# Graph 1's aggregate in three float32r passes, behind its convolution, and another order of the opening

### What does this kernel compute?

```python
h = relu(bn(conv1d(xc, conv1_w, 0)))                  # 1 tap
h = bn(conv1d(h, conv2_w, 8))                         # 17 taps
x_conv = relu(h + xc)
s = x @ w_se.T + b_se
A = exp(-dist(s, s)) * mask
msg = relu(x @ w_msg.T + b_msg)
x_nmp = einsum('bnm,bmd->bnd', A, msg)                # the aggregate
y = x + gru([x_conv, x_nmp], x)                       # r, z and n gates
x = layernorm(y)
z = x @ W.T + bW                                      # attention over the edges
att = softmax(where(adj > 0, leaky(ai + aj), -9e15))
out = layernorm(x + att @ z)
```

### What was edited?

The dummy products of `stay_warm` go. In the shared taps of graph 0, four instead of two even taps are plain float32 products, and they come behind the summed taps of each part; the turn of the distance terms moves between the third and the fourth part. The bias product of the attention constant moves from `turn_W` to the opening. The shift of x moves from VectorE to ScalarE, the low part of x of graph 0 from GpSimd to VectorE. For graph 1, ScalarE and VectorE split `msg` and `AT` into high and low parts, the aggregate is made of twelve float32r products in place of four float32 ones, and it stands behind `conv2_odd` and not ahead of it.

```diff
-        PLAIN_EVEN = 2
+        PLAIN_EVEN = 4
...
# ScalarE
+            def shift_x(g):
+                act.wait_ge(x_loaded[g], 16)
+                act.wait_ge(bn_ready, 1)
+                if g:
+                    act.wait_ge(s["x_shared_done"], g)
+                act.activation(x_shifted[:], xT[:, g, :], ACT.Identity,
+                               bias=bn_shift[:, 1:2]).then_inc(s["x_shifted_done"], 1)
...
-                act.activation(msg[:], msg_raw[:, :, 0:D], ACT.Relu).then_inc(s["msg_done"], 1)
+                act.activation(msg_high[:] if g else msg[:], msg_raw[:, :, 0:D], ACT.Relu).then_inc(s["msg_done"], 1)
+            def masked_high(c):
+                act.wait_ge(s[f"AT_done{c}"], G)
+                act.activation(AT_high[:, c, :], AT[:, c, :], ACT.Copy).then_inc(s[f"AT_high_done{c}"], 1)
...
             h_difference_high(0)
+            shift_x(0)
             weights_high("far")
...
             gate_weights_high()
+            shift_x(1)
             conv_relu(0)
...
             exp_dist(1, 2)
+            masked_high(0)
+            masked_high(1)
             exp_dist(1, 3)
             hidden_n(1)
+            masked_high(2)
+            masked_high(3)
             leaky(0, 0)
             leaky(0, 1)
             leaky(0, 2)
             leaky(0, 3)
-            aggregate_out(1)
             exp_scores(0, 0)
             exp_scores(0, 1)
             exp_scores(0, 2)
+            conv_relu(1)
             exp_scores(0, 3)
-            conv_relu(1)
+            aggregate_out(1)
...
# VectorE
+            def message_low():
+                dve.wait_ge(s["msg_done"], G)
+                dve.scalar_tensor_tensor(out=msg_low[:], in0=msg_raw[:, :, 0:D], scalar=0.0, in1=msg_high[:].bitcast(F32),
+                                         op0=ALU.max, op1=ALU.subtract).then_inc(s["msg_low_done"], 1)
+            def masked_low(c):
+                dve.wait_ge(s[f"AT_high_done{c}"], 1)
+                dve.tensor_tensor(AT_low[:, c, :], AT[:, c, :], AT_high[:, c, :].bitcast(F32),
+                                  ALU.subtract).then_inc(s[f"AT_low_done{c}"], 1)
...
             distance_terms(0)
+            fold_att_const()
+            x_low(0)
             sum_taps(2)
             sum_taps(3)
             h_difference_low(0)
+            weights_low("far")
             weights_low("near")
-            weights_low("far")
             messages(1, 0)
-            shift_x(0)
             shared_sum(0)
...
             distance_terms(1)
-            shift_x(1)
+            conv_sum_up(0)
             edge_mask(0, 3)
             edge_mask(0, 2)
-            conv_sum_up(0)
...
             aggregate_low(0)
-            fold_att_const()
...
             edge_mask(1, 3)
+            message_low()
             n_hidden(0)
...
             z_rows(0)
+            masked_low(0)
+            masked_low(1)
             mask_scores(0, 0)
             mask_scores(0, 1)
             mask_scores(0, 2)
             mask_scores(0, 3)
+            masked_low(2)
+            conv_sum_up(1)
+            masked_low(3)
+            conv_low(1)
             aggregate_low(1)
-            conv_sum_up(1)
-            conv_low(1)
...
# TensorE
+            def aggregate_three():
+                pe.wait_ge(s["msg_low_done"], 1)
+                pe.wait_ge(s["E_done"], C * G)
+                for c in range(C):
+                    pe.wait_ge(s[f"AT_high_done{c}"], 1)
+                    pe.matmul(B_A[:], msg_high[:, c, :], AT_high[:, c, :], start=c == 0, stop=False)
+                    pe.matmul(B_A[:], msg_low[:, c, :], AT_high[:, c, :], start=False, stop=False)
+                    pe.wait_ge(s[f"AT_low_done{c}"], 1)
+                    last = pe.matmul(B_A[:], msg_high[:, c, :], AT_low[:, c, :], start=False, stop=c == C - 1)
+                last.then_inc(s["nmp_mm"], 1)
...
                 for part, (begin, end) in enumerate(SUMMED):
-                    if part in (0, 2):
-                        conv2_even_plain(part // 2)
...
+                    if part < 2:
+                        conv2_even_plain(2 * part)
+                        conv2_even_plain(2 * part + 1)
+                    if part == 2:
+                        uv_turn(0)
...
             rows_everywhere()
+            attention_bias()
             message(0, 0)
             message(0, 1)
-            stay_warm()
             conv2_shared_plain(0)
-            uv_turn(0)
             conv1(1)
-            message(1, 0)
-            conv2_even(0, PLAIN_EVEN, 4)
             distances(0, 0)
             distances(0, 1)
-            conv2_even(0, 4, 8)
+            message(1, 0)
+            conv2_even(0, PLAIN_EVEN, EVEN)
             distances(0, 2)
-            conv2_even(0, 8, EVEN)
...
             aj_everywhere(0)
-            aggregate(1)
             conv2_odd(1, 0, 3)
             conv2_odd(1, 3, 6)
             conv2_odd(1, 6, ODD)
+            aggregate_three()
             rz_hidden(2, (0, 1))
+            rz_hidden(1, (0, 1))
             rz_messages(2, (0, 1))
-            rz_hidden(1, (0, 1))
             rz_messages(1, (0, 1))
```

More of the change, by code:

```diff
@@ L121, in resnorm_kernel @@
         msg = sb("msg", [P, C, D])
+        msg_high, msg_low = sb("msg_high", [P, C, D], F32R), sb("msg_low", [P, C, D], F32R)
+        AT_high, AT_low = sb("AT_high", [P, C, N], F32R), sb("AT_low", [P, C, N], F32R)
         s_sq = sb("s_sq", [P, C, SE])
@@ L227, in resnorm_kernel @@
         z_w_ready, att_const_ready = sem("z_w_ready"), sem("att_const_ready")
+        att_const_mm = sem("att_const_mm")
         out_stored = sem("out_stored")
@@ L232, in resnorm_kernel @@
             "h_even_done xh_done0 xh_done1 xl_done0 xl_done1 x_shifted_done conv1_mm h1_done h_diff_done hho_done hlo_done hhd_done "
+            "AT_high_done0 AT_high_done1 AT_high_done2 AT_high_done3 AT_low_done0 AT_low_done1 AT_low_done2 AT_low_done3 msg_low_done "
             "hld_done msg_mm msg_raw_done msg_done uv_sh uv_sl uv_squares uv_sum1 uv_sum "
@@ L435, in _ @@
             distance_squares(0)
-            x_low(0)
             weights_low("sums")
@@ L478, in W_out @@
             def W_out():
-                act.wait_ge(W_turned, 2)
+                act.wait_ge(W_turned, 1)
                 act.activation(z_w[:], B_IN[:, 0:D + 2], ACT.Copy).then_inc(z_w_ready, 1)
@@ L765, in fold_att_const @@
             def fold_att_const():
-                dve.wait_ge(z_w_ready, 1)
                 dve.wait_ge(rows_ready, 1)
-                dve.tensor_tensor(att_const[:], B_IN[:, D + 2:D + 4], att_b, ALU.add).then_inc(att_const_ready, 1)
+                dve.wait_ge(att_const_mm, 1)
+                dve.tensor_tensor(att_const[:], B_IN[:, 0:2], att_b, ALU.add).then_inc(att_const_ready, 1)
             def h_odd_low(g):
@@ L1200, in turn_W, with attention_bias @@
                 pe.wait_ge(cols_loaded, 16)
+                pe.wait_ge(att_const_ready, 1)
                 pe.transpose(B_IN[:, 0:D], W_centred[:], ident[:])
                 pe.matmul(B_IN[:, D:D + 2], W_centred[:], att_w, start=True, stop=True).then_inc(W_turned, 1)
-                pe.matmul(B_IN[:, D + 2:D + 4], bW_col.to_broadcast([P, P]), att_w, start=True, stop=True).then_inc(W_turned, 1)
+            def attention_bias():
+                pe.wait_ge(cols_loaded, 16)
+                pe.matmul(B_IN[:, 0:2], bW_col.to_broadcast([P, P]), att_w, start=True, stop=True).then_inc(att_const_mm, 1)
             def uv_turn(g):
@@ L1237, in conv2_even @@
                         pe.wait_ge(s["hld_done"], g + 1)
-                        pe.wait_ge(split["near"], 1)
+                        if g:
+                            pe.wait_ge(split["near"], 1)
                         if g:
@@ L1415, in rows_everywhere @@
                 pe.matmul(B_C[:, 0:AUG + D + 2], ones[:], row[:], start=True, stop=True).then_inc(rows_mm, 1)
-            def stay_warm():
-                warm_up(B_HN, 4)
             def conv1(g):
@@ L1482, in n_sum @@
                 pe.wait_ge(gates_split, 1)
-                pe.wait_ge(att_const_ready, 1)
+                pe.wait_ge(z_w_ready, 1)
                 if PARTS[k][1]:
```

### Where does the old version spend its time?

One profiled execution on the slowest core, in us unless ns is written; L12 is line 12 of the kernel. 1 busy time (PEld: TensorE's weight loads), 2 busy tenths in 40 slices (PEclk: granted clock), 3 DMA queues, 4 the chain that ended last, 5 costly groups with the idle time before them and its releaser, 6 DMA issues.

```text
span 74.6 us, 1429 instructions; the slowest of 8 cores (74.1 to 74.6 us)
## 1 busy us (share of the span) xinstructions
PE 67.2 (90%) x424; PEld 54.5 (73%) x424; DVE 54.3 (73%) x154; ACT 42.8 (57%) x84; POOL 24.7 (33%) x61
## 2 busy tenths in 40 slices
PE   3999997999999999999999999999999999999000
PEld 1336675689994586889999944999999897899000
DVE  5203849969999999969988679344299869998900
ACT  0635574299490094579333084989569299943600
POOL 5164981009999456000003300010000701119600
PEclk9999999999999999999999999999999999999985
DMA  1888989999999300000000000000000000000081
GB/s 15 238 166 256 250 221 354 337 263 352 331 338 308 132 4 0 0 0 0 4 0 9 0 4 0 0 0 0 0 9 0 0 0 4 0 0 0 0 246 35
DMA packets 4633, 7.24 MB, mean 97 GB/s; under 512 B 401, under 2 KB 1810, under 8 KB 4626
## 3 DMA queue, kind: packets, MB, share of 16 engines
q1 hardware_dynamic: 3952, 6.88, 30.9%
q10 hardware_dynamic: 674, 0.27, 1.4%
HBM read 6.63 MB, written 0.52 MB: 96 GB/s over the span
## 4 chain that ended last, share of the span: by engine, by line
PE 76%; DMA 10%; DVE 5%; SPq 2%; issue 1%; DVEq 0%
DMA attention_space<-weights_dram 10%; PE bank L1393 10%; PE bank L1311 9%; PE bank L1177 9%; PE bank L1178 8%; PE bank L1179 8%; PE bank L1380 4%; PE bank L1183 4%; PE bank L1187 4%; PE bank L1184 4%; PE bank L1460 3%; PE bank L1225 2%; PE bank L1336 2%; DVE attention_space L1054 2%; PE bank L1213 1%; DVE out_sb L1006 1%
## 5 line engine op out<-in xcount | busy, mean ns | idle before, releaser
L1177 PE MATMUL bank<-hh,wh 128*128 128x256 f32 x41 | 12.1, 295 | 0.0
L1178 PE MATMUL bank<-hl,wh 128*128 128x256 f32 x41 | 11.6, 282 | 0.0
L1179 PE MATMUL bank<-hh,wl 128*128 128x256 f32 x41 | 11.6, 282 | 0.0
L367 POOL TENSOR_TENSOR rstd<-mv,half_power 128x2 f32<-128x2 f32 (+1 forms) x3 | 2.8, 927 | 18.6 <-DVE mv L896 18.6
L1393 PE MATMUL bank<-z,attention_space 128*128 128x128 f32 x64 | 8.3, 278 | 0.1
L1178 PEld LDWEIGHTS bank<-hl,wh 128*128 128x128 f32 x41 | 7.7, 189 | 0.5 <-issue 0.2
L1177 PEld LDWEIGHTS bank<-hh,wh 128*128 128x128 f32 x41 | 7.8, 189 | 0.3 <-issue 0.2
L1393 PEld LDWEIGHTS bank<-z,attention_space 128*128 128x128 f32 x64 | 7.6, 192 | 0.5 <-DVE attention_space L1002 0.3
L1179 PEld LDWEIGHTS bank<-hh,wl 128*128 128x128 f32 x41 | 7.7, 188 | 0.0
L960 DVE TENSOR_TENSOR AT<-E,adjT 128x512 f32<-128x512 f32 x8 | 7.6, 955 | 0.2 <-ACT E L519 0.2
L1311 PE MATMUL bank<-AT,msg 128*128 128x512 f32 x16 | 7.2, 592 | 0.0
(11 more groups left out here) (158 smaller groups left out, 168.3 us busy)
## 6 DMA issues: line engine op xcount, KB each, us to landing
adjT<-adjT_dram SPq DMA_DIRECT2D x2, 1024.0 KB, 13.9
adj_in<-adj_dram SPq DMA_DIRECT2D x2, 1024.0 KB, 15.0
attention_space<-weights_dram SPq DMA_DIRECT2D x1, 576.0 KB, 7.8
xT<-xT_dram SPq DMA_DIRECT2D x2, 256.0 KB, 6.1
attention_space<-weights_dram SPq DMA_DIRECT2D x2, 256.0 KB, 5.7
gate_w<-weights_dram SPq DMA_DIRECT2D x1, 384.0 KB, 10.8
out_dram<-out_sb ACTq DMA_DIRECT2D x1, 256.0 KB, 2.6
out_dram<-out_sb SPq DMA_DIRECT2D x2, 128.0 KB, 3.4
```

The costliest lines, as they stand in the source:

```text
L1177: pe.matmul(out, w[0], r[0], start=start, stop=False)
L1178: pe.matmul(out, w[0], r[1], start=False, stop=False)
L1179: return pe.matmul(out, w[1], r[0], start=False, stop=stop)
```

### How fast was the old version?

| what | value |
|---|---|
| time, median of 3 runs | 76.38 us (76.21 to 76.64) |
| profiled execution, its own time | 76.44 us |
| its span on the slowest core | 74.6 us |
| TensorE products (PE), busy | 67.2 us, 90% of the span |
| VectorE (DVE), busy | 54.3 us, 73% |
| ScalarE (ACT), busy | 42.8 us, 57% |
| GpSimd (POOL), busy | 24.7 us, 33% |
| chain that ended last | PE 76%, DMA 10%, DVE 5% |

### Faster or slower?

New time over old: 0.9884, so faster.

The changed kernel takes 75.60 us (median of 6 runs, 75.39 to 75.65) beside 76.49 us of the kernel before: ratio 0.9884, 95% interval 0.9859 to 0.9909. That is 0.89 us, where 1.2 us were forecast.

A forecast was written before the change was run, and what follows sets the result against it. TensorE was taken to bound the kernel from 11.8 us on, almost to the end. Gains of 1.75 us less 0.55 us of waits gave 1.2 us net, so 75.2 us, range 74.4 to 76.2 us.

The forecast's parts named there:

- TensorE bounds the kernel, and a product off its queue counts in full: From 11.8 us to the last attention chunks: TensorE's waits chain almost unbroken, so removed products count fully if other engines follow.
- The opening wins about 1.1 us: Opening and shared taps: about 0.2 us before the shared taps end, 0.7 us later, 0.2 us behind the first aggregate.
- TensorE would wait 0.2 us at the turn for the low part of the first aggregate: Turn at 30.0 us: VectorE's low part, ending at 29.8 us before, would come later, costing TensorE some 0.2 us.
- The 0.47 us of the forecast: Opening: TensorE's wait for the summed taps, to be filled by two more plain taps and the bias product.
- The second aggregate: Graph 1: twelve float32r passes save 0.65 us; the fourth chunk's low part comes some 0.4 us late on VectorE.
- The moved relu and copy stay hidden behind the hidden products: Behind graph 1's aggregate: its moved relu and copy cost TensorE no time, as the hidden products now stand in one row.
- An unchanged clock: Whole kernel: the 1.2 us gain to 75.2 us was forecast with the clock the same as before.

### Why was the prediction right, and where it was wrong?

The kernel got faster by 0.89 us (75.60 us, ratio 0.9884), inside the forecast range of 74.4 to 76.2 us and 0.4 us above the 75.2 us forecast. The main cause is the opening: four dummy products of TensorE were dropped together with an order of the real products that leaves no wait in their place. With the new opening alone the kernel took 75.57 us, as much as with the whole change. With the dummies put back into the changed kernel it took 76.57 us, the time of the kernel before. The removal alone doesn't do it: the kernel before without its dummies took 76.23 us, since the first plain tap then waited for GpSimd's differences (0.65 us on one core) and the summed taps were waited for (0.36 us there). So neither the removal nor the new order alone brings the gain. Which move of the new order takes those waits away was not separated.

**TensorE bounds the kernel, and a product off its queue counts in full.** Right in the new order, in the profiled execution of the changed kernel from the first tap product on; in three other executions with the new order one core of eight still waited for the summed taps (0.42 to 1.22 us). In the old opening it didn't hold: TensorE's waits there absorbed most of what was taken off.

**The opening wins about 1.1 us: dummies out, two plain taps in, 0.47 us of waiting filled, 0.7 us of passes off the later stretch, 0.2 us of the bias product off behind the first aggregate.** The sum was right, 1.04 us: 0.82 us up to the first aggregate and 0.22 us behind it. The reason for it was wrong in one step, the two more plain taps. With two plain taps in place of four that stretch took 15.37 us, against 15.46 us in the changed kernel: the taps carry none of it. A plain tap takes 0.43 us in the opening and its three passes 0.36 us later, so on a queue that waits for nothing, the move saves nothing and costs 0.14 us for two. The Trainium skill says in "FP8 and Floating Point Precision", section "TensorE Precision Notes", that true float32 takes four passes through the array; by that a plain tap would cost four thirds of three passes, an estimate that counts a float32r pass as one of the four. The trace's 0.43 to 0.36 us is 1.2, below it. What was won is the dummies' 0.85 us and some 0.3 us of waits; the 0.3 is an estimate, the 0.82 us with the taps' 0.14 and the bias product's 0.22 us added and the dummies taken off. The 0.47 us of the forecast was the wait on the slowest core; four of the eight cores of the kernel before had no wait over 0.1 us there. The bias product itself nets nothing: it takes 0.25 us in the opening and 0.22 us off the stretch behind the first aggregate.

**TensorE would wait 0.2 us at the turn for the low part of the first aggregate.** Wrong in sign. On the mean of the cores VectorE had that low part 1.47 us earlier (28.07 us against 29.54), the turn came only 0.93 us earlier (28.97 against 29.90), and TensorE lost a wait: before, three of the eight cores took 3.82 us from the first hidden product up to the turn and the others 3.60; in the changed kernel all took 3.58 us.

**The second aggregate: 0.65 us less by twelve passes, 0.4 us given back because the fourth low part comes late.** The mechanism was right and so was the price of the passes; the wait was put too small, and with it the sign was wrong. The stretch that holds this aggregate went from 6.74 to 6.80 us. With the third and fourth low part made back to back (and the copy of the aggregate put ahead of the relu), it took 6.24 us and the kernel 74.97 us: the wait for the fourth low part costs 0.56 us, not 0.4. Another 0.16 us go in a wait for the third low part, which the forecast left out. Together that is 0.72 us, against some 0.66 us that the passes save (0.50 measured, with the third wait still in it). With the new aggregate alone, under the old opening, the kernel took 76.69 us, ratio 1.0022 (0.9998 to 1.0045). So this half of the change brought nothing: a gain of 0.25 us was forecast for it and 0.06 us were lost, 0.31 us in all, as much as the whole forecast missed. That is partly luck, as the other misses cancel: 0.30 us more than forecast at the turn, 0.06 us less in the opening, and 0.22 us lost to a later start in the profiled execution.

**The moved relu and copy stay hidden behind the hidden products.** Right: no wait follows the aggregate on TensorE.

**An unchanged clock.** Right as far as the records show: in both kernels the granted clock on the page is under 0.9 only in the last two of forty slices of the span, and the old kernel without its dummies was not slower (76.23 us). In the changed kernel's profiled execution the first tap product ended 0.22 us later on the mean of the cores; by the stretches alone the gain would have been 1.08 us.

### What carries over to other kernels?

Filler on a saturated engine is worth only what waits behind it: before removing it, look what the next real work would wait for, and reorder that first; removal alone gave 0.24 us here, the new order with the dummies kept nothing, both together 0.9 us. When a product is split into cheaper passes, the passes' operands become a new deadline on other engines: place the last low part by when its pass needs it, for one operation of 0.7 us in front of it cost 0.56 us here, most of the 0.66 us that the split saved. Moving work into an early gap pays only if a gap remains there.

### What did the runs show that was not expected?

In the new order the spread of the start reaches the end. The start-up dummies and the first tap product of the changed kernel on core 1 and on core 4, timeline of TensorE of each core:

```profile
1.18 3.26 PE L1463 MATMUL bank<-blank 128*128 128x512 bf16 x8 [1.18 <-DVE blank L768]
4.66 1.12 PE L1482 MATMUL bank<-xT,first 128*128 128x512 f32 x2 [0.23 <-DMA first<-weights_dram]
```

```profile
1.18 3.60 PE L1463 MATMUL bank<-blank 128*128 128x512 bf16 x8 [1.18 <-DVE blank L768]
4.56 1.92 PE L1482 MATMUL bank<-xT,first 128*128 128x512 f32 x2
```

And the spans of these cores:

```profile
core 1: 72.9 us, clock 0.996
...
core 4: 73.8 us, clock 0.984
```

The same product took 1.12 us on one core and 1.92 us on the other, with a granted clock of 1.00 in the records of both between 4 and 7 us. The difference isn't in the product alone: on core 4 the eight dummies ahead of it hold TensorE for 3.38 us (1.18 to 4.56), 0.42 us each, while four of the same dummies, put back behind the messages, took 0.86 us, 0.21 each. So TensorE starts at half its later pace, and the granted clock doesn't show it; on core 1 the pace rose before the product, on core 4 only in it or behind it. What sets that moment was not tried. In the changed kernel the time from the end of the first tap product to TensorE's end is 61.7 to 62.0 us on all eight cores, so the 0.7 us between the earliest and the latest core reach the end in full. Before, that time was between 62.5 and 63.7 us: an early core gave its lead back in waits for the taps. A kernel without waits hands the spread of its start on to its end. It need not be the slowest start that ends last, though: with the low parts earlier, the longest core was the one whose first tap product ended first (5.47 us), as it then waited 1.22 us for the first summed taps.
